# All heads of a local attention: q scaled on GpSimd, maxima subtracted on TensorE, two exponentials a tile

## The chip, the cores and the metric

The kernel runs on the 8 cores of one Trainium2 chip. The cores exchange nothing: each batch of the input is done by two of them, each on 640 tokens. The metric is the device time of the slowest core in microseconds (us); the time before is the median of 3 runs, 650.47 us (650.15 to 650.62).

## What is computed

A causal attention over 1024 tokens with a residual and a layer norm, then six layers of local attention and a gated feed-forward, then a last layer norm. The attention of a layer, which the change touches:

```python
q, k = l2norm(q) * qs, l2norm(k) * ksc            # over the 64 numbers of a head, 16 heads
q = q * cos * scale + rotate_half(q) * sin * scale
k = k * cos * inv + rotate_half(k) * sin * inv
sim = einsum('bhwie,bhwje->bhwij', q, k of this window and the one before) * 8.0
attn = softmax(where(mask, -max, sim), -1)         # windows of 32 tokens
out = (attn @ v) @ Wo
```

l2norm divides by the root of the sum of squares, and that factor is one number per token and head. It may be applied to q or, later, to the scores of that token and head.

## The kernel before

**Tiles and periods.** A core's 640 tokens are 5 tiles of 128 tokens (partitions); six layers make 30 tiles T. The program is written by hand for each engine: a loop over steps s calls pieces (small functions), each with its own offset, so that in one step a queue works on pieces of three or four neighbouring tiles. The order of the calls in this list is the order of the engine's queue. Waits are on semaphores that count tiles. In three of the five steps of a layer the pieces of a feed-forward chunk (two tiles, two tiles, one tile) stand among them: shift, mean, centre, squares, variance, deviation, diagonal, spread, normed, gain, low_part (its layer norm), up, gates, hidden, down, add_y. I call the stretch from one weighing on TensorE to the next a period; a layer has five.

**One tile's way.** TensorE multiplies the tile with the q, k and v weights, each split in two float32r parts, so three matmuls of 128x512 for a bank (project_k, project_q, values; L619 to L621). ScalarE squares q and k out of PSUM (L845, L850). VectorE multiplies with the rotary table into t1 and t2 (rotate, L1036 and L1040) and sums the squares by head (L1068, L1073). GpSimd adds t1 and t2 (add_k L481, add_q L485) and raises the sums to the power -1/2 (norm_k L472, norm_q L477), one number a head. k is scaled with it on VectorE (scale_k, L1086); q isn't. TensorE turns q and k (transposes, L598) into a ring of two PSUM banks that v, the probabilities p and the outputs o share; ScalarE copies them out (v also VectorE). For each half of 8 heads, a bank, TensorE puts the mask there (L655) and adds the 16 small products q k (scores, L659). VectorE takes the maximum by head (top, L1092) and multiplies it with the factor of q and -1 (bias, L1100). ScalarE computes the exponentials, one instruction a head, since scale and bias differ by head:

```python
for n in range(HALF * j, HALF * (j + 1)):                       # L893, 8 heads
    e = nc.scalar.activation(prob[:, n * DH:(n + 1) * DH], banks(4, 2)[:, n * DH:(n + 1) * DH], ACT.Exp,
                             bias=nb[:, T % 2, n:n + 1], scale=rn[:, T % 2, 0, n:n + 1])
```

VectorE sums and inverts (total L1111, inverse L1116), TensorE turns p and weighs v (weigh, L671) into the two banks of the scores, VectorE divides (share, L1122), TensorE turns o and multiplies with Wo (outputs, L680), VectorE adds the residual (add_x).

**What holds what.** There is one t1 for q: rotate_q0 of the next tile waits until both halves of q are turned. Scores of the next tile wait for share, as they use the banks that it reads. The mean, variance and spread of a chunk use bank 4, between the exponentials of one tile and its weighing. GpSimd also splits weights (L339, four pieces a layer) and does squares (L490) and deviation (L496) of the layer norm.

## Time and profile before

| what | us |
|---|---|
| median of 3 runs | 650.47 |
| the profiled execution | 648.95 |
| its span on the slowest core, core 4 | 647.1 |
| spans of the 8 cores | 643.1 to 647.1 |
| TensorE busy | 571.1 |
| weight loads of TensorE | 457.9 |
| ScalarE busy | 521.0 |
| VectorE busy | 513.5 |
| GpSimd busy | 410.2 |

Busy is the time that an engine's rows cover. The granted clock of TensorE is 1.00 in the windows of the steady part, and 0.965 to 0.978 in the mean of the cores. The trace has a row for each instruction: start, length, engine, line, what it writes and reads, and in brackets how long its engine stood idle before it and which engine's instruction ended that.

### The profile page before, as it was taken

The page shows a single profiled execution, that of the slowest core. Times are in us where ns is not written, and L with a number is a line of the kernel's source. Part 1 is how long each engine was busy: PE and PEld are TensorE (multiplying, and loading weights), DVE is VectorE, ACT ScalarE, POOL GpSimd, SP SyncE. Part 2 cuts the span into 40 slices and gives each one's busy share as a digit, 9 for nine tenths or more (in the row PEclk, how much of TensorE's full clock was granted, in tenths as well). Part 3 has the DMA queues.
Part 4 walks back from the last instruction along what each step waited for, and adds up shares of the span by engine and source line. Part 5 has one row for each costly group of instructions (what it writes and reads, how often), then busy time and mean ns, then how long its engine had stood idle before and what let it go on. Part 6 is the DMA issues. An engine that isn't in the chain of part 4 may idle for free.

```text
span 647.1 us, 18098 instructions; the slowest of 8 cores (643.1 to 647.1 us)
## 1 busy us (share of the span) xinstructions
PE 571.1 (88%) x6615; PEld 457.9 (71%) x6615; DVE 513.5 (79%) x932; ACT 521.0 (81%) x1115; POOL 410.2 (63%) x204
## 2 busy tenths in 40 slices
PE   5966799999998999999899999899999998998774
PEld 2644578778787777787687778687777786876663
DVE  0758988888897788988888988798988897988333
ACT  3614888989898989898989898999889888989621
POOL 7537777675785675875865876776776665755101
PEclk9978899999999999999999999999999999999985
DMA  8321434343433242433342432443332223221200
GB/s 224 90 83 42 103 84 104 78 104 88 120 96 81 75 108 68 123 96 78 88 110 71 124 82 72 110 102 101 96 90 47 66 67 92 67 68 36 49 1 21
DMA packets 34593, 55.11 MB, mean 85 GB/s; under 512 B 9806, under 2 KB 14156, under 8 KB 34508
## 3 DMA queue, kind: packets, MB, share of 16 engines
q1 hardware_dynamic: 31258, 50.45, 31.0%
q10 hardware_dynamic: 3250, 3.52, 2.1%
q8 instruction: 55, 0.90, 0.6%
q14 instruction: 30, 0.25, 0.1%
HBM read 22.14 MB, written 0.33 MB: 35 GB/s over the span
## 4 chain that ended last, share of the span: by engine, by line
PE 55%; ACT 18%; issue 11%; DVE 8%; POOL 6%; ACTq 1%; DMA 1%; SPq 0%; DVEq 0%; POOLq 0%
PE ps L598 14%; ACT prob L894 10%; PE ps L659 8%; PE ps L671 6%; PE ps L680 6%; POOL rn L472 4%; PE ps L619 3%; PE ps L620 3%; PE ps L621 3%; DVE on L1122 2%; PE ps L655 2%; PE ps L714 2%; ACT L894 2%; DVE t L1040 2%; PE ps L716 2%
## 5 line engine op out<-in xcount | busy, mean ns | idle before, releaser
L894 ACT ACTIVATE prob<-ps,nb,rn 128x64 f32<-128x64 f32 x480 | 148.9, 418 | 6.7 <-DVE nb L1100 6.0
L477 POOL TENSOR_TENSOR rn<-ss,half 128x16 f32<-128x16 f32 x30 | 87.2, 2906 | 35.1 <-DVE ss L1081 35.1
L485 POOL TENSOR_TENSOR t<-t 128x1024 f32<-128x1024 f32 x30 | 71.0, 2367 | 53.2 <-DVE t L1040 53.1
L472 POOL TENSOR_TENSOR rn<-ss,half 128x16 f32<-128x16 f32 x30 | 87.6, 2920 | 22.3 <-DVE ss L1077 21.3
L481 POOL TENSOR_TENSOR t<-t 128x1024 f32<-128x1024 f32 x30 | 72.7, 2422 | 38.3 <-DVE t L1040 38.3
L1036 DVE TENSOR_TENSOR t<-ps,rot 128x1024 f32<-128x1024 f32 x60 | 73.2, 1220 | 20.8 <-ACT sq L845 19.4
L598 PE MATMUL ps<-ident,t 128*128 128x128 f32 x480 | 72.8, 279 | 17.1 <-ACT vsb L874 9.3
L598 PEld LDWEIGHTS ps<-ident,t 128*128 128x128 f32 x480 | 54.0, 141 | 37.4 <-issue 24.4
L1040 DVE TENSOR_TENSOR t<-ps,rot 128x512 f32<-128x512 f32 x120 | 76.7, 681 | 0.0
L868 ACT COPY kpad<-ps 64x512 f32<-64x512 f32 x120 | 69.3, 577 | 2.5 <-PE ps L598 1.0
L659 PE MATMUL ps<-kpad,qT 128*32 128x128 f32 x1920 | 64.9, 276 | 0.0
L680 PE MATMUL ps<-oT,wo 128*128 128x128 f32 x480 | 60.5, 279 | 1.5 <-ACT oT L828 1.0
L619 PE MATMUL ps<-wqk_lo,xs_hi 128*128 128x512 f32 x120 | 57.0, 475 | 4.6 <-DVE xs_lo L1017 4.5
L671 PE MATMUL ps<-vbd,pT 128*32 128x128 f32 x1920 | 60.3, 279 | 0.7 <-DVE ysh L1159 0.7
L659 PEld LDWEIGHTS ps<-kpad,qT 128*32 128x32 f32 x1920 | 48.7, 109 | 16.3 <-issue 16.3
L671 PEld LDWEIGHTS ps<-vbd,pT 128*32 128x32 f32 x1920 | 52.1, 112 | 11.3 <-issue 10.3
L680 PEld LDWEIGHTS ps<-oT,wo 128*128 128x128 f32 x480 | 55.9, 192 | 5.3 <-issue 4.8
L1092 DVE TENSOR_REDUCE mx<-ps 128x8 f32<-128x512 f32 x60 | 41.3, 689 | 18.5 <-PE ps L659 18.5
L828 ACT COPY pT<-ps 128x512 f32<-128x512 f32 x60 | 33.5, 588 | 21.7 <-PE ps L598 15.6
L621 PE MATMUL ps<-wqk_hi,xs_hi 128*128 128x512 f32 x120 | 49.2, 410 | 0.0
L620 PE MATMUL ps<-wqk_hi,xs_lo 128*128 128x512 f32 x120 | 49.2, 410 | 0.0
L828 ACT COPY oT<-ps 128x512 f32<-128x512 f32 x60 | 32.7, 593 | 17.5 <-PE ps L598 17.5
(130 smaller groups left out, 1358.0 us busy)
## 6 DMA issues: line engine op xcount, KB each, us to landing
vbd<-vsb SPq DMA_DIRECT2D x480, 64.0 KB, 2.0
raw<-in_wqkv SPq DMA_DIRECT2D x18, 512.0 KB, 3.7
rot<-in_rot SPq DMA_DIRECT2D x6, 640.0 KB, 4.5
wo<-in_wo ACTq DMA_DIRECT2D x5, 512.0 KB, 4.2
raw<-in_w SPq DMA_DIRECT2D x6, 341.0 KB, 3.2
qk_sc<-in_qk_sc SPq DMA_DIRECT2D x6, 128.0 KB, 5.9
w<-in_w ACTq DMA_DIRECT2D x5, 128.0 KB
t<-in_xT SPq DMA_DIRECT2D x1, 512.0 KB, 4.1
```

The source lines that it names most:

```text
L472: nc.gpsimd.tensor_tensor(rn[:, T % 2, 1, :], ss[:, T % 2, 1, :], half[:, :], ALU.pow).then_inc(k_norm, 1)
L477: nc.gpsimd.tensor_tensor(rn[:, T % 2, 0, :], ss[:, T % 2, 0, :], half[:, :], ALU.pow).then_inc(q_norm, 1)
L481: nc.gpsimd.tensor_tensor(t1[:, 1, :], t1[:, 1, :], t2[:, 1, :], ALU.add).then_inc(k_added, 1)
L485: nc.gpsimd.tensor_tensor(t1[:, 0, :], t1[:, 0, :], t2[:, 0, :], ALU.add).then_inc(q_added, 1)
L598: mm = nc.tensor.transpose(ps[:, bank, m * P:(m + 1) * P], src[:, o:o + P], ident[:, :])
L619: nc.tensor.matmul(ps[:, bank, :], xs_hi[:, T % 2, :], lo, start=True, stop=False)
L659: mm = nc.tensor.matmul(ps[w * WIN:(w + 1) * WIN, 4 + j, (m % 4) * P:(m % 4 + 1) * P], qT[:, T % 2, m, w * WIN:(w + 1) * WIN], kpad[:, m, ...
L671: mm = nc.tensor.matmul(ps[w * WIN:(w + 1) * WIN, 4 + m // 4, (m % 4) * P:(m % 4 + 1) * P], pT[:, m, w * WIN:(w + 1) * WIN], vbd[:, T % 2, ...
L680: mm = nc.tensor.matmul(ps[:, 1, 0:P], wo[:, m, :], oT[:, m, :], start=(m == 0), stop=(m == PAIRS - 1))
L894: e = nc.scalar.activation(prob[:, n * DH:(n + 1) * DH], banks(4, 2)[:, n * DH:(n + 1) * DH], ACT.Exp, bias=nb[:, T % 2, n:n + 1], scale=r ...
L1036: nc.vector.tensor_tensor(by_head(t1[:, g, :]), src, cos, ALU.mult).then_inc(done, 1)
L1040: nc.vector.tensor_tensor(by_head(t2[:, g, :])[:, :, e:e + DH // 2], src[:, :, DH // 2 - e:DH - e], sin, ALU.mult).then_inc(done, 1)
```

## The change

For all heads, q is multiplied with its factor by GpSimd (scale_q) after the sum of t1 and t2 and ahead of its turns, which wait for q_ready now. The scores in PSUM are then complete but for the maximum. The maximum by head is written negated in float32r (nmax), and TensorE adds it to the scores in their bank with one matmul a half: the weights are an identity, the moving operand is nmax, each number read 64 times (lower). ScalarE then needs neither scale nor bias by head, and does 512 columns in one instruction. The bias pieces of VectorE go. The norms stay powers on GpSimd. One copy of the identity is added at the start of ScalarE. The lists of pieces are written in another order on all four engines.

```diff
-        mx = sb("mx", [P, 2, HEADS])
-        nb = sb("nb", [P, 2, HEADS])
+        identr = sb("identr", [P, P], F32R)
+        nmax = sb("nmax", [P, 2, HEADS], F32R)
...
                 def norm_q(T):
                     pool.wait_ge(q_low, T + 1)
-                    after(pool, exp_done, 2 * (T - 1))
+                    after(pool, q_ready, T - 1)
                     nc.gpsimd.tensor_tensor(rn[:, T % 2, 0, :], ss[:, T % 2, 0, :], half[:, :], ALU.pow).then_inc(q_norm, 1)
...
+                def scale_q(T):
+                    pool.wait_ge(q_added, T + 1)
+                    pool.wait_ge(q_norm, T + 1)
+                    nc.gpsimd.tensor_tensor(by_head(t1[:, 0, :]), by_head(t1[:, 0, :]), per_head(rn[:, T % 2, 0, :]), ALU.mult).then_inc(q_ready, 1)
...
                 def turn_q(T, j):
-                    pe.wait_ge(q_added, T + 1)
+                    pe.wait_ge(q_ready, T + 1)
                     turn("q", T, j, t1[:, 0, :])
...
+                def lower(T, j):
+
+                    if T == 0:
+                        pe.wait_ge(identr_ready, 1)
+                    pe.wait_ge(top_ready[j], T + 1)
+                    top = nmax[:, T % 2, HALF * j:HALF * (j + 1)]
+                    nc.tensor.matmul(ps[:, 4 + j, :], identr[:, :], per_head(top, HALF), start=False, stop=True,
+                                     skip_group_check=True).then_inc(lowered, 1)
...
                 nc.scalar.copy(vnat[:, :, :].rearrange("p k c -> p (k c)"), banks(6, 2)).then_inc(s1_v, 1)
+                nc.scalar.copy(identr[:, :], ident[:, :]).then_inc(identr_ready, 1)
...
                     after(act, turned["p"], 2 * T)
-                    act.wait_ge(nb_ready[j], T + 1)
+                    act.wait_ge(lowered, 2 * T + j + 1)
                     act.wait_ge(s1_pv, TILES)
-                    for n in range(HALF * j, HALF * (j + 1)):
-                        e = nc.scalar.activation(prob[:, n * DH:(n + 1) * DH], banks(4, 2)[:, n * DH:(n + 1) * DH], ACT.Exp,
-                                                 bias=nb[:, T % 2, n:n + 1], scale=rn[:, T % 2, 0, n:n + 1])
-                    e.then_inc(exp_done, 1)
+                    nc.scalar.activation(prob[:, j * 512:(j + 1) * 512], ps[:, 4 + j, :], ACT.Exp).then_inc(exp_done, 1)
...
                     dve.wait_ge(s_done, 2 * T + h + 1)
-                    after(dve, nb_ready[h], T - 1)
-                    nc.vector.tensor_reduce(mx[:, T % 2, HALF * h:HALF * (h + 1)], by_head(ps[:, 4 + h, :]), AX.X, ALU.max).then_inc(mx_ready[h], 1)
-
-                def bias(T, h):
-
-                    dve.wait_ge(q_norm, T + 1)
-                    after(dve, exp_done, 2 * (T - 1))
-                    dve.wait_ge(mx_ready[h], T + 1)
-                    heads = slice(HALF * h, HALF * (h + 1))
-                    nc.vector.scalar_tensor_tensor(out=nb[:, T % 2, heads], in0=mx[:, T % 2, heads], scalar=-1.0, in1=rn[:, T % 2, 0, heads],
-                                                   op0=ALU.mult, op1=ALU.mult).then_inc(nb_ready[h], 1)
+                    nc.vector.tensor_reduce(nmax[:, T % 2, HALF * h:HALF * (h + 1)], by_head(ps[:, 4 + h, :]), AX.X, ALU.max,
+                                            negate=True).then_inc(top_ready[h], 1)
...
                 for s in STEPS:
-                    at_tile(s - 34, values, 0)
-                    at_chunk(s - 34, down)
...
+                    at_tile(s - 18, scores, 0)
+                    at_tile(s - 19, turn_o, 0)
...
+                    at_tile(s - 18, lower, 0)
+                    at_tile(s - 19, outputs)
...
```

On GpSimd, in a period with a layer norm (rn is the factor: L472 that of k, L477 that of q; sqc and rstd are squares and deviation; t1 is q or k), before:

```order
L485 TENSOR_TENSOR t1<-t1,t2 128x1024 [waits q_parts]
L472 TENSOR_TENSOR rn<-ss,half 128x16 [waits k_ready,k_low]
L490 TENSOR_TENSOR sqc<-xc 128x256 [waits xc_ready]
L496 TENSOR_TENSOR rstd<-var,half 128x2 [waits diag_ready,var_ready]
L477 TENSOR_TENSOR rn<-ss,half 128x16 [waits exp_done,q_low]
```

and with the change:

```order
L485 TENSOR_TENSOR t1<-t1,t2 128x1024 [waits q_parts]
L472 TENSOR_TENSOR rn<-ss,half 128x16 [waits k_ready,k_low]
L495 TENSOR_TENSOR sqc<-xc 128x256 [waits xc_ready]
L501 TENSOR_TENSOR rstd<-var,half 128x2 [waits diag_ready,var_ready]
L477 TENSOR_TENSOR rn<-ss,half 128x16 [waits q_ready,q_low]
L490 TENSOR_TENSOR t1<-t1,rn 128x1024 [waits q_norm,q_added]
L481 TENSOR_TENSOR t1<-t1,t2 128x1024 [waits k_parts]
```

The power of q, which waited for exponentials of an earlier tile, now waits for its own product two tiles back, and the product stands behind it, ahead of the next tile's sum.

On TensorE, from the weighing (L671 before, L686 with the change) to the scores of the next tile, in a period without up-projection, before:

```order
L671 MATMUL ps<-vbd,pT 32x128 [waits exp_done,v_moved,p_copied]
L671 MATMUL ps<-vbd,pT 32x128 x31
L598 MATMUL ps<-ident,t1 128x128 [waits k_copied,q_added]
L598 MATMUL ps<-ident,t1 128x128 x3
L655 MATMUL ps<-maskw,identb 128x512 [waits k_copied,k_carried,q_copied,on_ready]
```

and with the change:

```order
L686 MATMUL ps<-vbd,pT 32x128 [waits exp_done,v_moved,p_copied]
L686 MATMUL ps<-vbd,pT 32x128 x31
L604 MATMUL ps<-ident,t1 128x128 [waits k_copied,q_ready]
L604 MATMUL ps<-ident,t1 128x128 x3
L604 MATMUL ps<-ident,t1 128x128 [waits k_copied,q_ready]
L604 MATMUL ps<-ident,t1 128x128 x3
L661 MATMUL ps<-maskw,identb 128x512 [waits k_copied,k_carried,q_copied,on_ready]
```

Both halves of q's turn now stand between weighing and scores; before it was one.

On TensorE, from the values of v to project_k (wv and wqk are the weights of v and of q and k), before:

```order
L621 MATMUL ps<-wv_hi,xs_hi 128x512
L598 MATMUL ps<-ident,t1 128x128 x4
L619 MATMUL ps<-wqk_lo1,xs_hi 128x512
L620 MATMUL ps<-wqk_hi1,xs_lo 128x512
L621 MATMUL ps<-wqk_hi1,xs_hi 128x512
```

and with the change:

```order
L627 MATMUL ps<-wv_hi,xs_hi 128x512
L676 MATMUL ps<-nmax,identr 128x512
L625 MATMUL ps<-wqk_lo1,xs_hi 128x512
L626 MATMUL ps<-wqk_hi1,xs_lo 128x512
L627 MATMUL ps<-wqk_hi1,xs_hi 128x512
```

The first half of q's turn has left this place, and the second lower (L676) has come; the first lower stands behind the scores, ahead of outputs.

## Rows read from the trace of the kernel before

**Rows 1.** The page's table: engine, busy us, share of the span, instructions.
```profile
PE 571.1 (88%) x6615; PEld 457.9 (71%) x6615; DVE 513.5 (79%) x932; ACT 521.0 (81%) x1115; POOL 410.2 (63%) x204
```
**Rows 2.** One layer by windows: stretch, us, busy us and instructions, clock, DMA.
```profile
317.35:411.44 94.09, 87.95 (x1080) 71.42 (x1079) 81.29 (x144) 85.03 (x183) 65.12 (x31) 1.00 0.37 94
```
**Rows 3.** TensorE's waits in that layer: us in all, times, longest.
```profile
PE ps L655 <- DVE on L1122: 1.9, 2, 0.9
PE ps L598 <- ACT vsb L874: 1.3, 3, 0.5
PE ps L619 <- DVE xs_lo L1017: 0.8, 2, 0.4
PE ps L694 <- POOL sqc L490: 0.7, 2, 0.4
PE ps L688 <- ACT prob L894: 0.5, 1, 0.5
PE ps L598 <- ACT pT L828: 0.5, 1, 0.5
PE ps L598 <- ACT prob L894: 0.4, 2, 0.2
```
**Rows 4.** Timeline of TensorE, variance to q's turn: start, length, idle before.
```profile
331.10 0.40 PE L620 MATMUL ps<-wqk_hi,xs_lo 128*128 128x512 f32 x1
331.34 0.40 PE L621 MATMUL ps<-wqk_hi,xs_hi 128*128 128x512 f32 x1
332.13 0.61 PE L694 MATMUL ps<-mean_c,sqc 128*128 128x1 f32 x4 [0.39 <-POOL sqc L490]
...
336.34 1.95 PE L671 MATMUL ps<-vbd,pT 128*32 128x128 f32 x64
338.23 0.66 PE L598 MATMUL ps<-ident,t 128*128 128x128 f32 x4
```
**Rows 5.** Groups of the whole run: busy us, mean ns, idle before.
```profile
L894 ACT ACTIVATE prob<-ps,nb,rn 128x64 f32<-128x64 f32 x480 | 148.9, 418 | 6.7 <-DVE nb L1100 6.0
L477 POOL TENSOR_TENSOR rn<-ss,half 128x16 f32<-128x16 f32 x30 | 87.2, 2906 | 35.1 <-DVE ss L1081 35.1
L485 POOL TENSOR_TENSOR t<-t 128x1024 f32<-128x1024 f32 x30 | 71.0, 2367 | 53.2 <-DVE t L1040 53.1
...
L828 ACT COPY pT<-ps 128x512 f32<-128x512 f32 x60 | 33.5, 588 | 21.7 <-PE ps L598 15.6
```
**Rows 6.** Timeline of all engines from a weighing to the next scores.
```profile
357.63 0.38 PE L671 MATMUL ps<-vbd,pT 128*32 128x128 f32 x5
...
357.95 0.66 PE L598 MATMUL ps<-ident,t 128*128 128x128 f32 x4
...
358.25 1.23 DVE L1122 TENSOR_TENSOR on<-ps,rden 128x1024 f32<-128x1024 f32 x1
...
359.54 0.39 PE L655 MATMUL ps<-maskw,identb 128*128 128x512 bf16 x1 [0.93 <-DVE on L1122]
...
359.86 1.08 PE L659 MATMUL ps<-kpad,qT 128*32 128x128 f32 x32
```
**Rows 7.** Timeline of GpSimd beside the stretch of Rows 4.
```profile
331.46 0.61 POOL L490 TENSOR_TENSOR sqc<-xc 128x256 f32<-128x256 f32 x1
333.35 0.70 POOL L496 TENSOR_TENSOR rstd<-var,half 128x2 f32<-128x2 f32 x1 [1.27 <-DVE var L1145]
334.02 2.90 POOL L477 TENSOR_TENSOR rn<-ss,half 128x16 f32<-128x16 f32 x1
```
**Rows 8.** Timelines: the table's scaling beside GpSimd's sum, and alone.
```profile
66.82 2.36 POOL L485 TENSOR_TENSOR t<-t 128x1024 f32<-128x1024 f32 x1 [0.55 <-DVE t L1040]
...
68.46 2.08 DVE L345 TENSOR_TENSOR rot<-rot,qk_sc 128x1280 f32<-128x1280 f32 x1
...
346.51 1.48 DVE L345 TENSOR_TENSOR rot<-rot,qk_sc 128x1280 f32<-128x1280 f32 x1
```

More of the change, by code:

```diff
@@ L193, in build @@
         PIECE_STEP = {K_PIECE: -4, Q_PIECE: -3, W1_PIECE: -2, V_PIECE: 0}
-        STEPS = range(-3, ALL + 86)
+        STEPS = range(-3, ALL + 123)
         def tile_at(s, behind):
@@ L740, in _ @@
                 for s in STEPS:
-                    at_tile(s - 34, values, 0)
-                    at_chunk(s - 34, down)
-                    at_tile(s - 34, values, 1)
-                    at_chunk(s - 33, mean)
-                    at_tile(s - 34, turn_q, 0)
-                    at_tile(s - 33, project_k)
-                    at_chunk(s - 33, variance)
-                    at_tile(s - 35, turn_p, 0)
-                    at_tile(s - 35, turn_p, 1)
-                    at_tile(s - 33, project_q, 0)
@@ new lines, in _ @@
+                    at_chunk(s - 17, down)
+                    at_tile(s - 17, values, 0)
+                    at_tile(s - 17, values, 1)
+                    at_chunk(s - 16, mean)
+                    at_tile(s - 18, lower, 1)
+                    at_tile(s - 16, project_k)
+                    at_chunk(s - 16, variance)
+                    at_tile(s - 18, turn_p, 0)
+                    at_tile(s - 18, turn_p, 1)
+                    at_chunk(s - 19, last_turn)
+                    at_tile(s - 16, project_q, 0)
@@ L766, in _ @@
+                    at_tile(s - 17, turn_k, 0)
+                    at_tile(s - 17, turn_k, 1)
+                    at_chunk(s - 16, spread)
+                    at_tile(s - 16, project_q, 1)
+                    at_tile(s - 18, weigh)
+                    at_tile(s - 17, turn_q, 0)
+                    at_tile(s - 17, turn_q, 1)
                     if s == -3:
                         rest_of_first()
+                    at_chunk(s - 16, up, 0)
+                    at_chunk(s - 16, up, 1)
             @block.scalar
@@ L938, in _ @@
[L938 to L948 removed]
+                    at_tile(s - 23, copy_p, 0)
@@ new lines, in _ @@
+                    at_tile(s - 23, copy_p, 1)
+                    at_tile(s - 21, square_k)
+                    at_tile(s - 22, copy_k, 0)
+                    at_chunk(s - 21, gain)
+                    at_tile(s - 22, copy_k, 1)
+                    at_tile(s - 21, square_q)
+                    at_tile(s - 22, copy_q, 0)
+                    at_tile(s - 20, fetch_one_of, 1)
+                    at_tile(s - 22, copy_q, 1)
+                    at_chunk(s - 21, gates, 0)
+                    at_tile(s - 23, copy_o, 0)
@@ L950, in _ @@
+                    at_tile(s - 23, copy_o, 1)
+                    at_weights(s - 21, round_weights, Q_PIECE)
+                    at_chunk(s - 21, gates, 1)
+                    at_chunk(s - 21, gates, 2)
+                    at_tile(s - 22, exps, 0)
+                    at_tile(s - 21, carry_k)
+                    at_tile(s - 20, fetch_one_of, 0)
             @block.vector
@@ L1206, in _ @@
                 for s in STEPS:
-                    at_tile(s - 45, top, 0)
-                    at_tile(s - 44, rotate_q1)
-                    at_tile(s - 45, bias, 0)
-                    at_chunk(s - 44, hidden, 0)
-                    at_chunk(s - 73, last_sum)
-                    at_chunk(s - 44, hidden, 1)
-                    at_tile(s - 45, top, 1)
-                    at_tile(s - 44, sum_k)
-                    at_chunk(s - 44, hidden, 2)
-                    at_tile(s - 41, next_rot)
@@ L1217, in _ @@
-                    at_tile(s - 46, add_x)
-                    at_tile(s - 44, floor_k)
+                    at_chunk(s - 57, add_y)
+                    at_tile(s - 56, fetch_one_of, 2)
+                    at_tile(s - 57, floor_q)
+                    at_chunk(s - 56, shift)
+                    at_tile(s - 56, fetch_one_of, 3)
+                    at_tile(s - 56, fetch_one_of, 1)
+                    at_tile(s - 56, fetch_one_of, 4)
+                    at_tile(s - 56, fetch_one_of, 0)
+                    at_chunk(s - 56, centre)
@@ new lines, in _ @@
+                    at_tile(s - 57, copy_v, 1)
+                    at_tile(s - 57, scale_k)
+                    at_chunk(s - 56, add_eps)
+                    at_chunk(s - 97, last_sum)
+                    at_tile(s - 58, total)
+                    at_chunk(s - 56, diagonal)
+                    at_tile(s - 53, next_rot)
+                    at_tile(s - 58, inverse)
+                    at_chunk(s - 56, normed)
+                    at_tile(s - 56, rotate_k0)
+                    at_tile(s - 56, rotate_k1)
@@ new lines, in _ @@
+                    at_chunk(s - 56, low_part)
+                    at_tile(s - 58, share)
+                    at_tile(s - 56, rotate_q0)
+                    at_tile(s - 56, rotate_q1)
+                    at_tile(s - 57, top, 0)
+                    at_tile(s - 56, sum_k)
+                    at_tile(s - 57, top, 1)
+                    at_chunk(s - 56, hidden, 0)
+                    at_chunk(s - 56, hidden, 1)
+                    at_tile(s - 56, floor_k)
+                    at_chunk(s - 56, hidden, 2)
@@ L1239, in _ @@
[L1239 to L1244 removed]
+                    at_tile(s - 58, add_x)
 def first_token(half):
```

114 lines of the change are left out of this document (31 added, 83 removed).

## The prediction

> **What bounds the kernel now.** I read the page's table of engines first [rows 1]: TensorE is busy for 88% of the span, ScalarE and VectorE for about 80% each. No engine can be named the bound from that, so the middle of the run is read by itself. The windows of the trace give one layer, five tiles, of the steady part [rows 2]: 94.09 us, in which TensorE is busy for 87.95, ScalarE for 85.0, VectorE for 81.3 and GpSimd for 65.1. Three queues are nearly full, so what counts is how they wait for one another, and TensorE is the one with the least room: its idle time is 6.1 us a layer. The list of its waits in that layer names nearly all of it, 13 stops of 0.2 to 0.9 us [rows 3].
>
> That list understates a stop, since the end of a matmul's row is modelled. In a product of 512 columns the next matmul starts 0.23 us after the last, while its row is 0.40 us long [rows 4]. So a stop costs about 0.17 us more than it shows: the variance starts 0.79 us after the matmul ahead of it, and its row shows 0.39 idle. With 0.17 for each of the 13, the stops are 6.1 + 2.2 = 8.3 us a layer. Counted instead from each group's start to the next over the whole layer, against what the same step takes where nothing waits, they are 9.1; the rest are stops so short that no idle time shows. TensorE issues for 85 to 86 us of the 94.
>
> **The change, part by part.**
>
> *ScalarE.* 16 exponentials of 418 ns a tile, 148.9 us in all [rows 5], become two of 128x512. The nearest row is the copy of 128x512 out of PSUM, 588 ns [rows 5], so a tile costs 1.2 us instead of 148.9 / 30 = 5.0: 19 of ScalarE's 85 us a layer. None of it counts by itself: it counts through the stops that end on ScalarE.
>
> *VectorE.* The two small bias instructions a tile (128x8) go; the maximum keeps its size and is written negated. Costed at nothing: VectorE waits for others in every tile.
>
> *GpSimd.* One product of 128x1024 a tile is added. The nearest row is its own sum of the same size, 2367 ns [rows 5]; I take 2.4 us. Bounds: the power, 2906 ns, above; 2.36 below. It is 12 us a layer on an engine at 65 of 94, so the engine has the time. What counts is that q's turns now wait for it.
>
> *TensorE.* Two matmuls of 128x512 a tile are added, ten a layer. Bounds: 0.23 us each, like a product inside a group [rows 4], and 0.32, the mask's matmul of the same shape with an identity as weights, from its start to the next start [rows 6]. I take 0.28, since it stands alone between other weights like the mask but has the products' type: **+2.8 us a layer** (2.3 to 3.2).
>
> *The stops that go,* from [rows 3], each with its 0.17, against the new lists:
> - The scores wait for the divided output of the tile before (L655 on L1122): 1.9 us in two stops, 2.2 whole. The division starts 0.24 us after the weighing's end, behind the reciprocal, and takes 1.23 [rows 6]; meanwhile TensorE has one half of q's turn, 0.45 us. Now both halves stand there, 0.87, and the reciprocal is done long before. Each stop shrinks from 1.1 to 0.55: -1.1.
> - q's first turn stood behind the values and waited for ScalarE's copy of v, 1.3 in three stops, 1.8 whole. It now stands behind the weighing; in its old place are the second lower and project_k, which need no bank of that ring: -1.8.
> - The variance waited for the squares, 1.0 whole: on GpSimd they start behind k's power. With the mean ahead of the second lower and all of project_k, 1.5 us, behind it, squares of 0.61 us [rows 7] are done in time: -1.0.
> - The mean (0.67), k's second turn (0.67) and the turn of the probabilities (0.74) waited for exponentials, or for copies queued behind them: -2.1.
> - project_k waited for xs_lo, 1.1 whole. Two of its tiles still need the feed-forward sum of the layer before, which stands ahead of it on VectorE; about 0.3 each stays: -0.5.
> - Of the short stops, 0.8, I take half: -0.4.
>
> Together -6.9 us a layer.
>
> *The stop that comes.* In three of five periods a layer norm lies in the loop, and there GpSimd has, in order: power of k, squares, deviation, power of q, and now the product with q. In the period shown, the deviation starts at 333.35, q's power at 334.02, and it ends at 336.92 [rows 7]; the product would end 2.4 later, at 339.3. TensorE, from the variance at 332.13, reaches the weighing at 336.34 and q's turn at 338.23 [rows 4]: the new list puts the same steps between the two. So the turn would wait 1.1 us. k's scaling no longer stands between variance and deviation on VectorE, which gives 0.2 back: 0.9, three times, **+2.7 us a layer**. In the two other periods squares and deviation are missing, and so is their wait for the variance: q's power starts earlier, and I count no stop. Queued behind q's turn is the up-projection, then the scores; the scores' own stop is hidden under them there, as before.
>
> Sum for a layer: -6.9 + 2.8 + 2.7 = -1.4 us. 28 of the 30 tiles run in such layers, 5.6 of them: -8 us. At the ends I count nothing: the first tile's q comes some 2 us later, and the last tile's exponentials, 148.9 / 60 = 2.5 us a half, shrink by about as much. The profiled execution took 648.95 us (span 647.1, 1.9 around it), 0.2% under the median of 650.47, so the difference is taken from the median: **643 us**.
>
> **Where GpSimd and VectorE meet.** The scaling of the rotary table, both inputs in SBUF, takes 1.48 us when GpSimd stands still, and 2.08 us where GpSimd's sum, started earlier, is in its last 0.7 us [rows 8]. So the new product can hold VectorE up. By the lists it meets mainly the rotations and the division, which read PSUM and one SBUF tensor, and my sum has nothing for it; if 0.6 us were met in each of the three periods and reached TensorE, it would add 1.8 a layer, 10 us in all, and the gain would be gone. The Trainium skill, page "SBUF — State Buffer", section "Who interferes with whom", says that a VectorE instruction with two SBUF inputs contends with a GpSimd instruction that reads SBUF; the row agrees.
>
> **The rivals.**
>
> *A. GpSimd's chain becomes the bound (slower).* One mechanism: q's product ends later than I work out, and TensorE waits at q's first turn. In the three periods with a layer norm there is no margin, so each 1 us there costs 3 us a layer, 17 us in all; 0.5 us of delay eats the gain. A product as long as the power (+0.5) gives 651, no change; one held up besides by VectorE's scaling of k, 1.2 us, gives 643 + 20 = 663. For it: the 0.9 us above, and the 2.08 of [rows 8]. Against: GpSimd's sums keep within 2.36 to 2.50 us on the trace.
>
> *B. TensorE is the bound already (slower).* If the old stops only move to other places, the 2.8 us a layer are simply added: +16, 666 us. It decides if less than 5.5 of the 9 us of stops go. Against it: each stop of [rows 3] has a named cause, and the new list moves or removes it. The Trainium skill, page "Perfetto Trace Analysis", section "Identifying the Most-Contended Engine", would optimise the engine with the highest occupancy first, and for TensorE judge by the share of weight loads. By the first, this change loads the wrong engine; by the second, 71.4 of 94.1 us here [rows 2], there is room.
>
> *C. More goes than I count (faster).* If q's turn, the scores and project_k find their inputs ready in nearly all periods, TensorE's issue time remains: 85.5 + 2.8 = 88.3, -5.8 a layer, 618 us; half-way is 630. For it: ScalarE falls to 66 of 94 us. Against: the wait for q's product does not depend on ScalarE.
>
> **How the numbers follow.** My forecast of 643 us has 0.58; with the bounds of its terms (the matmul 0.23 to 0.32, the product 2.36 to 2.9) its own range is 640 to 654. A has 0.17, B 0.10, C 0.15. A measurement of this kernel can tell about 0.2%, 1.3 us, from no change. Faster by more: 0.51 of my 0.58, and C, 0.66. Within: 0.07 of mine and 0.02 of A, 0.09. Slower: the rest of A, and B, 0.25. The range that leaves out 2 in 10 goes from 625, most of C, to 659, into A.
>
> **What would show it.** Right: ScalarE's busy time falls by some 110 us; TensorE has a new wait for the product on GpSimd, three times a layer, 0.5 to 1 us idle each; it no longer waits for the copy of v, for squares or for exponentials; the scores' wait for the division is about half; a layer takes some 92.7 us. Wrong: a product longer than 2.9 us or a wait for it over 1.5 us (A), the old stops still there under other names (B), or a layer under 90 us (C).

## The result, and the profile after

The changed kernel takes 628.12 us (median of 4 runs, 627.89 to 628.61) against 650.31 of the kernel before beside it: a ratio of 0.9661 (95% interval 0.9647 to 0.9674), 22 us faster. The forecast was 643 us, 7.5 faster: the sign was right, the size a third of what came. The time lies in the range of 625 to 659. Now and then one die runs an execution at a lower granted clock; the times here and below leave such executions out. The profiled execution took 628.61, against 648.95 before: 20.3 less. The page's table of engines, as in [rows 1]:

```profile
PE 567.3 (91%) x6675; PEld 469.9 (75%) x6675; DVE 505.2 (81%) x872; ACT 413.0 (66%) x696; POOL 467.0 (75%) x234
```

ScalarE fell by 108 us, GpSimd rose by 57, TensorE is as busy as before. One layer by windows (stretch, us, busy us and instructions of TensorE, its weight loads, VectorE, ScalarE, GpSimd, clock, DMA share, GB/s):

```profile
216.67:307.09 90.42, 87.52 (x1090) 73.70 (x1089) 79.84 (x135) 67.67 (x115) 74.64 (x36) 1.00 0.38 98
```

90.42 us against the 94.09 of [rows 2]: 3.7 less, where 1.4 were forecast. Times 5.6 that is 20.6, so nearly all of the gain lies in the layers, as forecast. All layers below are these same five tiles; the next layer of this trace is 91.06, with a wait of 0.9 for the move of v. TensorE's waits in the layer shown, as in [rows 3] (us in all, times, longest):

```profile
PE ps L604 <- POOL t L490: 1.3, 3, 0.7
PE ps L661 <- DVE on L1128: 0.8, 2, 0.4
PE ps L625 <- DVE xs_lo L1032: 0.5, 2, 0.3
PE ps L686 <- DMA vbd<-vsb: 0.3, 1, 0.3
```

With 0.17 for each of the 8 stops that is 2.9 + 1.4 = 4.3 us, against 8.3 before. The waits for the copy of v, for squares and for exponentials are gone. The scores (L661) still wait 0.8 in two stops, 1.1 whole, as worked out; project_k (L625) 0.8 whole; new are the product on GpSimd (L604), 1.8 whole in the three periods with a layer norm (0.25, 0.69 and 0.37 idle each, where 0.5 to 1 was forecast), and the move of v (L686), 0.5. The groups behind the terms (busy us, mean ns, idle before):

```profile
L485 POOL TENSOR_TENSOR t<-t 128x1024 f32<-128x1024 f32 x30 | 71.1, 2369 | 19.8 <-DVE t L1055 19.7
...
L490 POOL TENSOR_TENSOR t<-t,rn 128x1024 f32<-128x1024 f32 x30 | 57.1, 1904 | 4.6 <-POOL rn L477 0.4
...
L911 ACT ACTIVATE prob<-ps 128x512 f32<-128x512 f32 x60 | 35.9, 598 | 23.1 <-PE ps L676 22.8
```

The product (L490) takes 1904 ns, not the 2.4 us that I took from the sum (L485, 2369), and less than my lower bound of 2.36. The exponentials (L911) take 598 ns, as the copy that stood for them. GpSimd in one period with a layer norm, with the variance on TensorE:

```profile
229.81 0.61 POOL L495 TENSOR_TENSOR sqc<-xc 128x256 f32<-128x256 f32 x1 [0.48 <-DVE xc L1146]
...
230.71 0.50 PE L709 MATMUL ps<-mean_c,sqc 128*128 128x1 f32 x4
...
231.66 0.70 POOL L501 TENSOR_TENSOR rstd<-var,half 128x2 f32<-128x2 f32 x1 [1.23 <-DVE var L1151]
...
232.33 2.90 POOL L477 TENSOR_TENSOR rn<-ss,half 128x16 f32<-128x16 f32 x1
```

and the end of that chain, on the same clock, beside weighing (L686) and q's turn (L604):

```profile
235.13 1.95 PE L686 MATMUL ps<-vbd,pT 128*32 128x128 f32 x64 [0.26 <-DMA vbd<-vsb]
...
235.37 1.90 POOL L490 TENSOR_TENSOR t<-t,rn 128x1024 f32<-128x1024 f32 x1
...
237.33 0.87 PE L604 MATMUL ps<-ident,t 128*128 128x128 f32 x6 [0.25 <-POOL t L490]
```

The order is the one forecast: the deviation waits for the variance, then power, then product, and q's turn starts 0.06 us after the product's end. It stands 0.3 us there, not 0.9: the product is 0.5 shorter.

### The profile page after: what moved, and what is told of

It is laid out like the page before. It is cut to its first block, busy times and chain, and to the rows that moved or that the text cites. A ratio compares the mean times of both kernels' runs of the same rounds, so it can differ in the third digit from the quotient of the medians.

```text
span 626.8 us, 17685 instructions; the slowest of 8 cores (623.7 to 626.8 us)
## 1 busy us (share of the span) xinstructions
PE 567.3 (91%) x6675; PEld 469.9 (75%) x6675; DVE 505.2 (81%) x872; ACT 413.0 (66%) x696; POOL 467.0 (75%) x234
## 4 chain that ended last, share of the span: by engine, by line
PE 44%; POOL 22%; DVE 16%; issue 13%; ACT 2%; DMA 1%; SPq 1%; DVEq 0%; POOLq 0%
PE ps L604 9%; POOL rn L477 7%; POOL rn L472 7%; PE ps L665 6%; POOL t L490 5%; PE ps L695 4%; DVE t L1055 3%; PE ps L686 3%; PE ps L625 3%; PE ps L740 3%; PE ps L627 2%; PE ps L626 2%; DVE t L1051 2%; PE ps L729 2%; DVE ss L1083 2%
## 5 line engine op out<-in xcount | busy, mean ns | idle before, releaser
L472 POOL TENSOR_TENSOR rn<-ss,half 128x16 f32<-128x16 f32 x30 | 87.3, 2910 | 19.4 <-DVE ss L1092 17.8
L477 POOL TENSOR_TENSOR rn<-ss,half 128x16 f32<-128x16 f32 x30 | 87.1, 2904 | 9.8 <-DVE ss L1096 9.8
L485 POOL TENSOR_TENSOR t<-t 128x1024 f32<-128x1024 f32 x30 | 71.1, 2369 | 19.8 <-DVE t L1055 19.7
L604 PE MATMUL ps<-ident,t 128*128 128x128 f32 x480 | 64.2, 276 | 8.4 <-POOL t L490 7.9
L604 PEld LDWEIGHTS ps<-ident,t 128*128 128x128 f32 x480 | 53.6, 141 | 20.3 <-POOL t L490 12.3
L665 PE MATMUL ps<-kpad,qT 128*32 128x128 f32 x1920 | 64.9, 276 | 0.0
L625 PE MATMUL ps<-wqk_lo,xs_hi 128*128 128x512 f32 x120 | 54.2, 451 | 11.2 <-DVE xs_lo L1032 11.2
L686 PEld LDWEIGHTS ps<-vbd,pT 128*32 128x32 f32 x1920 | 52.4, 112 | 13.6 <-issue 13.6
L686 PE MATMUL ps<-vbd,pT 128*32 128x128 f32 x1920 | 60.3, 279 | 2.5 <-DMA vbd<-vsb 1.4
L665 PEld LDWEIGHTS ps<-kpad,qT 128*32 128x32 f32 x1920 | 48.8, 109 | 16.3 <-issue 16.3
L490 POOL TENSOR_TENSOR t<-t,rn 128x1024 f32<-128x1024 f32 x30 | 57.1, 1904 | 4.6 <-POOL rn L477 0.4
L695 PEld LDWEIGHTS ps<-oT,wo 128*128 128x128 f32 x480 | 58.2, 192 | 1.6 <-issue 0.9
L695 PE MATMUL ps<-oT,wo 128*128 128x128 f32 x480 | 58.5, 275 | 0.7 <-ACT oT L846 0.7
L846 ACT COPY pT<-ps 128x512 f32<-128x512 f32 x60 | 32.3, 591 | 36.0 <-PE ps L604 35.8
L846 ACT COPY oT<-ps 128x512 f32<-128x512 f32 x60 | 32.2, 590 | 30.2 <-PE ps L604 30.2
L911 ACT ACTIVATE prob<-ps 128x512 f32<-128x512 f32 x60 | 35.9, 598 | 23.1 <-PE ps L676 22.8
L1106 DVE TENSOR_REDUCE nmax<-ps 128x8 fp32r<-128x512 f32 x60 | 41.2, 686 | 10.8 <-PE ps L665 9.8
```

The lines of the kernel that those rows point to most:

```text
L472: nc.gpsimd.tensor_tensor(rn[:, T % 2, 1, :], ss[:, T % 2, 1, :], half[:, :], ALU.pow).then_inc(k_norm, 1)
L477: nc.gpsimd.tensor_tensor(rn[:, T % 2, 0, :], ss[:, T % 2, 0, :], half[:, :], ALU.pow).then_inc(q_norm, 1)
L485: nc.gpsimd.tensor_tensor(t1[:, 0, :], t1[:, 0, :], t2[:, 0, :], ALU.add).then_inc(q_added, 1)
L490: nc.gpsimd.tensor_tensor(by_head(t1[:, 0, :]), by_head(t1[:, 0, :]), per_head(rn[:, T % 2, 0, :]), ALU.mult).then_inc(q_ready, 1)
L604: mm = nc.tensor.transpose(ps[:, bank, m * P:(m + 1) * P], src[:, o:o + P], ident[:, :])
L625: nc.tensor.matmul(ps[:, bank, :], xs_hi[:, T % 2, :], lo, start=True, stop=False)
```

## Experiments

Times are medians; the ratio is to the kernel before, run beside each (650.3 to 651.3 us, 649.5 in the last row); the layer is of the slowest core's trace, and a neighbouring layer mostly differs from it by up to 0.6, so differences of layers are read beside the times. The changed kernel is 0.9661.

| kernel | us | ratio (95%) | layer |
|---|---|---|---|
| e1_no_product | 622.1 | 0.956 (0.953 to 0.958) | 89.25 |
| e2_long_product | 711.6 | 1.093 (1.090 to 1.095) | 105.67 |
| e3_16_exps | 631.2 | 0.970 (0.967 to 0.972) | 90.91 |
| e4_no_lower | 624.5 | 0.959 (0.957 to 0.961) | 89.32 |
| e5_16_exps_scaled | 682.2 | 1.049 (1.047 to 1.051) | 99.56 |
| e6_lists_alone | 709.0 | 1.088 (1.084 to 1.092) | 104.65 |
| e7_operations_alone | 699.2 | 1.074 (1.071 to 1.078) | 103.18 |
| e8_weigh_first | 633.4 | 0.974 (0.971 to 0.976) | 91.22 |
| f1_split_power | 635.2 | 0.977 (0.974 to 0.979) | 91.94 |
| f2_half_product | 623.6 | 0.959 (0.957 to 0.961) | 89.53 |
| f3_half_division | 628.2 | 0.966 (0.963 to 0.968) | 90.43 |
| f4_all_three | 635.3 | 0.977 (0.974 to 0.979) | 92.02 |
| g1_no_first_lower | 622.6 | 0.956 (0.955 to 0.958) | 89.34 |
| g2_no_second_lower | 627.7 | 0.964 (0.963 to 0.966) | 90.39 |
| g3_division_copy | 637.2 | 0.979 (0.977 to 0.981) | 91.82 |
| h1_lower_at_values | 658.5 | 1.013 (1.010 to 1.016) | 96.20 |

### What the product costs

**e1_no_product**

```diff
-                    after(pool, q_ready, T - 1)
+                    after(pool, q_added, T - 1)
...
-                    at_tile(s - 81, scale_q)
...
-                    pe.wait_ge(q_ready, T + 1)
+                    pe.wait_ge(q_added, T + 1)
```

> Leaves out the product of q with its factor (the scores are then not scaled by q's norm); q's turns wait for the sum only; all else as in the changed kernel (628.1 us). Theory 1, the product's end sets TensorE's new stop: the three stops between weighing and q's turn in a layer (0.32, 0.76, 0.44 us over the unstopped 0.20) go, 1.5 us a layer, times 5.6 layers = 8.4 us: 620 us (618 to 622). Rival, another wait takes its place (division, spread, xs_lo): 626 to 628.

Measured: 622.1 us, 1.2 us a layer less: theory 1, somewhat less than it said. TensorE's waits:

```profile
PE ps L664 <- DVE on L1127: 1.4, 2, 0.7
PE ps L624 <- DVE xs_lo L1031: 0.5, 2, 0.3
```

The product's stops, 1.8 whole, are gone, and the scores' wait has grown from 0.8 to 1.4: a third of what q's turn no longer waits, the scores now wait for the division.

**e2_long_product**

```diff
-                    nc.gpsimd.tensor_tensor(by_head(t1[:, 0, :]), ..., ALU.mult).then_inc(q_ready, 1)
+                    nc.gpsimd.tensor_tensor(by_head(t1[:, 0, :]), ..., ALU.mult).then_inc(q_scaled, 1)
+                    pool.wait_ge(q_scaled, T + 1)
...
+                    one = ones[:, :].rearrange("p (o c) -> p o c", o=1).broadcast_to([P, INNER // P, P])
+                    q = t1[:, 0, :].rearrange("p (o c) -> p o c", c=P)
+                    nc.gpsimd.tensor_tensor(q, q, one, ALU.mult).then_inc(q_ready, 1)
```

> The changed kernel with a second product of q behind the first, 128x1024 with ones, a tile of 128 numbers read eight times. Duration: 2.37 us like GpSimd's sum, if the factor's operand (one number read 64 times) is what makes the first product take 1.90; 1.90 if the multiplication is quicker than the addition. Theory 1, the product is on the path in the three periods with a layer norm and has 1.4 us to spare in a fourth: with 2.37 a layer gains 3 x 2.4 + 1.0 = 8.2 us, times 5.6 = 46: 674 us; with 1.90 it is 6.2 and 35: 663 us. Rival, GpSimd has room elsewhere and TensorE is the bound: under 640 us.

Measured: 711.6 us, 83 above the changed kernel, nearly twice theory 1. The groups on GpSimd:

```profile
L497 POOL TENSOR_TENSOR t<-t,ones 128x1024 f32<-128x1024 f32 x30 | 71.6, 2385 | 2.4
...
L491 POOL TENSOR_TENSOR t<-t,rn 128x1024 f32<-128x1024 f32 x30 | 57.1, 1903 | 4.3
```

Both are multiplications of 128x1024. With a second operand read from one place to the next (L497) it takes as long as the sum; with one number read 64 times (L491) 0.48 us less. So the way the operand is read made my row the wrong one, not the operation. (The two also cut the columns differently, 8 x 128 and 16 x 64; that was not tried by itself.) The Trainium skill, page "GPSIMD Engine Reference", section "3.1 Elementwise — side-by-side cycle accounting", puts a tensor_tensor at about 2.6 cycles an element, since two inputs share the read port, and gives 4497 ns as measured for an addition of 2048 float32 elements; half of that, 2.25 us, is an estimate for 1024. The sum here, 2.37, roughly agrees; the product with the repeated number, 1.90, lies below it, and there the measurement decides.

By the estimate below, the rest of the 83 us is the clock. A layer has 15.2 us more, not the 8.2 of the chain, while the stops for the product grow from 1.3 in three to 9.6 in four, about those 8.2. One of them, of 3.03 us, begins at 301.35; its row, and the windows around it (columns as above; the last but two is the granted clock):

```profile
304.38 1.31 PE L611 MATMUL ps<-ident,t 128*128 128x128 f32 x8 [3.03 <-POOL t L497]
```

```profile
304.00:305.00 1.00, 0.62 (x6) 0.63 (x7) 0.00 (x0) 0.00 (x0) 1.00 (x2) 1.00 0.32 80
305.00:306.00 1.00, 1.00 (x8) 1.00 (x7) 0.10 (x1) 0.81 (x2) 1.00 (x1) 0.55 0.52 127
306.00:307.00 1.00, 1.00 (x7) 1.00 (x7) 1.00 (x1) 0.42 (x2) 1.00 (x2) 0.50 0.07 16
...
311.00:312.00 1.00, 1.00 (x7) 1.00 (x6) 1.00 (x2) 0.40 (x1) 0.27 (x1) 0.53 0.00 0
312.00:313.00 1.00, 1.00 (x27) 0.68 (x29) 0.34 (x1) 0.88 (x3) 0.00 (x0) 1.00 0.00 0
```

TensorE stands until 304.38; within about 1 us of its restart the clock is granted at 0.50, the 1.2 GHz level, and it stays there into the last stretch but one, some 7 us. The three periods in which that happens have a mean clock of 0.93, 0.86 and 0.93 over 23.8, 24.6 and 23.8 us, the two others 1.00. What is missing from 1.00, times the length, is 1.7 + 3.4 + 1.7 = 6.8 us, an estimate that takes TensorE as the limit there; 7.0 were to be explained. The layer of the changed kernel, with stops up to 0.7, has 1.00 throughout.

### What the maxima on TensorE cost

**e4_no_lower, g1_no_first_lower, g2_no_second_lower**

```diff
-                    at_tile(s - 18, lower, 0)
-                    at_tile(s - 18, lower, 1)
...
-                    act.wait_ge(lowered, 2 * T + j + 1)
+                    act.wait_ge(top_ready[j], T + 1)
```

(the last two leave out one of the lines each, and keep the wait for the other).

> The changed kernel without the matmuls that add the negated maxima; the exponentials wait for the maxima only (they are taken of the scores as they stand). Theory 3, TensorE pays for each from start to start, 0.27 for the first of a tile and 0.33 for the second, 3.0 us a layer, and nothing hides it: times 5.6 = 17: 611 us. Rival, the time given back turns into longer waits for the product or the division: over 620 us.

> The changed kernel without the first lower of each tile (its half of the exponentials waits for the maximum only). Theory 6, of the two lowers only the first costs TensorE anything: with both gone (e4_no_lower) the step to outputs fell by 0.21 us in every period, five times a layer: 1.05 us, times 5.6 = 6: 622 us. Rival, both cost their start-to-start time, 0.27 and 0.33, and e4_no_lower gave the rest away elsewhere: 628 - 5 x 0.27 x 5.6 / 2, no clear half: 624 to 626 us.

> The changed kernel without the second lower of each tile. Theory 6, it costs nothing: in two periods project_k waits for xs_lo right behind it and waits as much longer, and in the three others the product behind the mean starts as much later as the lower took (0.36 instead of 0.14 and 0.30, and 1.50 instead of 1.40): 627 to 629 us. Rival, it costs its 0.30 to 0.40 in the three periods with a mean: 1.1 us a layer, times 5.6 = 6: 622 us.

Measured: the layers are 89.32, 89.34 and 90.39 us against 90.42. The first lower costs 1.1 us a layer, the second nothing, and both together no more than the first: theory 6, and theory 3 (both from start to start, 611 us) fails. By the timeline of TensorE (start, length), the changed kernel from the last scores (L665) over lower (L676) and outputs (L695) to the values (L625):

```profile
224.17 1.08 PE L665 MATMUL ps<-kpad,qT 128*32 128x128 f32 x32
225.18 0.48 PE L676 MATMUL ps<-nmax,identr 128*128 128x512 f32 x1
225.50 1.95 PE L695 MATMUL ps<-oT,wo 128*128 128x128 f32 x16
227.20 0.47 PE L625 MATMUL ps<-wv_lo,xs_hi 128*128 128x512 f32 x1
```

and without the first lower:

```profile
222.27 1.08 PE L665 MATMUL ps<-kpad,qT 128*32 128x128 f32 x32
223.28 2.05 PE L695 MATMUL ps<-oT,wo 128*128 128x128 f32 x16
225.09 0.48 PE L625 MATMUL ps<-wv_lo,xs_hi 128*128 128x512 f32 x1
```

3.03 us against 2.82: the lower adds 0.21. It moves outputs back by 0.32, from 1.01 behind the scores' start to 1.33, but outputs behind it then take 0.11 less to the values, 1.70 instead of 1.81. The second: without it, project_k's wait for xs_lo in two periods grows from 0.5 to 0.9 us in all, and from a mean of one tile to its variance 1.74 us pass instead of 1.84, as the product behind the mean starts later.

**h1_lower_at_values**

```diff
-                    at_tile(s - 18, lower, 0)
                     at_tile(s - 19, outputs)
                     at_chunk(s - 17, down)
+                    at_tile(s - 18, lower, 0)
                     at_tile(s - 17, values, 0)
```

> f2_half_product (623.6 us) with the first lower behind outputs and the feed-forward's last product, right ahead of the values, where a float32r product follows, as it does behind the second lower. Theory 6, a lower between a float32 group and a float32r product costs nothing, as the product's own late start hides it: the 1.05 us a layer of the first lower go, 6 us: 618 us. Rival, the first half of the exponentials, some 1.8 us later, holds up ScalarE's copy of v or the probabilities: 623 us or more.

Measured: 658.5 us, 35 above f2_half_product and 1.3% above the kernel before. The rival came, by work that it did not name. Timeline around one first lower (L679), with ScalarE's exponentials (L914) and the first of its two roundings of x (L839), and TensorE's longest wait:

```profile
274.03 0.46 PE L679 MATMUL ps<-nmax,identr 128*128 128x512 f32 x1
...
274.66 0.60 ACT L914 ACTIVATE prob<-ps 128x512 f32<-128x512 f32 x1 [1.80 <-PE ps L679]
...
275.67 0.29 ACT L839 CAST xs_hi<-xT 64x128 fp32r<-64x128 f32 x1
...
276.31 0.28 DVE L1034 TENSOR_TENSOR xs_lo<-xT,xs_hi 64x128 fp32r<-64x128 f32 x1 [1.14 <-ACT xs_hi L840]
```

```profile
PE ps L628 <- DVE xs_lo L1035: 4.6, 4, 2.1
```

ScalarE waits 1.80 us for the lower, and what stands behind the exponentials in its queue, above all the rounding of x for the next tile, waits too; xs_lo (L1034) follows, and project_k waits for it 4.6 us a layer, against 0.5 in f2_half_product. The place saved nothing either: lower and values together take 0.2 us more than the values alone (1.70 from their start to the mean, against 1.47 in the changed kernel).

### Lists and operations

**e3_16_exps and e5_16_exps_scaled**

```diff
-                    nc.scalar.activation(prob[:, j * 512:(j + 1) * 512], ps[:, 4 + j, :], ACT.Exp).then_inc(exp_done, 1)
+                    for n in range(HALF * j, HALF * (j + 1)):
+                        e = nc.scalar.activation(prob[:, n * DH:(n + 1) * DH], banks(4, 2)[:, n * DH:(n + 1) * DH], ACT.Exp)
+                    e.then_inc(exp_done, 1)
```

(e5_16_exps_scaled adds bias=nil[:, n:n + 1], scale=ones[:, n:n + 1]).

> The changed kernel, lists and all, with the exponentials as 16 instructions of 128x64 a tile again instead of two of 128x512 (no scale, no bias, same result). ScalarE gets its 19 us a layer back, 86 of 90. Theory 2, the old stops went because ScalarE has room: those that ended on ScalarE come back, 3.9 us a layer, times 5.6 = 22: 650 us. Rival, the new lists removed them and ScalarE's room is worth little: 628 to 633 us.

> The changed kernel with 16 exponentials of 128x64 a tile, each with a scale (ones) and a bias (zeros) read by partition, as before; same result. In e3_16_exps one without the two took 251 ns and not the 418 of before, so ScalarE's old load was not back; here it should be, 5.0 us a tile against 1.2. Theory 2, the old stops went because ScalarE has room, and the new lists lean on the short exponentials: the second half of a tile, 2.5 us instead of 0.6, ends after TensorE wants the probabilities, some 1.3 us in each of the five periods, 6.5 us a layer, times 5.6 = 36: 650 to 670 us. Rival, the lists removed the stops whatever ScalarE has to do: 628 to 635 us. If one takes 251 ns again, the scale and bias are not what made it 418.

Measured: 631.2 and 682.2 us. One exponential of each:

```profile
L912 ACT ACTIVATE prob<-ps 128x64 f32<-128x64 f32 x480 | 62.2, 251 | 22.7 <-PE ps L676 22.3
```

```profile
L917 ACT ACTIVATE prob<-ps,nil,ones 128x64 f32<-128x64 f32 x480 | 148.6, 414 | 17.6 <-PE ps L678 16.4
```

The first run told little of ScalarE's room: 16 exponentials without scale and bias are 2.1 us a tile, not 5.0. The Trainium skill, page "ScalarE: Activation LUTs", section "What ACT_TABLE_LOAD costs", says that each operand read by partition adds about 93 ns to an activation. The two rows differ by 163 ns with two such operands, 186 by that figure (an estimate), so the trace agrees roughly. The second run restores the old length, and the layer is 9.1 us longer. TensorE's waits (part of the list):

```profile
PE ps L606 <- ACT prob L917: 5.4, 5, 1.8
PE ps L627 <- DVE xs_lo L1040: 2.5, 3, 1.1
```

All five turns of the probabilities wait for exponentials, 1.1 us on the mean, and xs_lo comes late too. The new lists lean on the short exponentials, more than theory 2 said.

**e6_lists_alone and e7_operations_alone**: pieces of the one kernel in the lists of the other, for e7 with the moves that its expectation names.

> The operations of the kernel before (16 exponentials with scale and bias, no product of q on GpSimd, no maxima on TensorE) in the lists of the changed kernel, each bias piece right behind its maximum. Theory 4, the lists alone removed the stops: no wait for the product (-1.2 us a layer by e1_no_product) and no lower (-1.1 by e4_no_lower): 615 to 628 us. Theory 2, the lists need the short exponentials: TensorE waits for the probabilities in most periods: 645 us or more.

> The operations of the changed kernel in the lists of the kernel before, with the moves that it can't run without: both turns of q behind the weighing and their two copies together, the product behind q's power, the first lower ahead of outputs, the second behind the mean. Theory 4, the lists carry the gain: of the stops of before, those for the copy of v (1.8 us a layer), half of the scores' (1.1) and those for exponentials (1.4) go, the product (1.2) and lower (1.1) come: -2.0, times 5.6 = -11: 639 us or more. Theory 2, the lighter ScalarE carries it: 625 to 632 us.

Measured: 709.0 and 699.2 us, both far slower than the kernel before. Theory 2 has the first and theory 4 the second, and neither has both. TensorE's longest waits in e6_lists_alone:

```profile
PE ps L605 <- ACT prob L902: 4.4, 3, 1.8
PE ps L695 <- DVE ysh L1142: 3.8, 2, 2.0
```

and in e7_operations_alone:

```profile
PE ps L604 <- POOL t L490: 4.6, 5, 1.4
PE ps L625 <- DVE xs_lo L1032: 2.8, 3, 1.1
```

In the first the exponentials are late (L605), and VectorE's shift, for which the mean waits (L695); in the second the product of q (L604) and xs_lo (L625). Part of both losses is the clock, granted at 0.97 in these layers against 1.00 before: by the estimate used above, 3.1 us of the 10.6 and 9.1 by which they are longer. So no share of the gain belongs to the lists or to the operations: each half alone loses 7 to 9% against the kernel before. A list is fitted to the durations in it. That holds for these two mixtures; others were not tried.

### Can the rest of the stops go?

**f2_half_product, f1_split_power**

```diff
+                def scale_q(T, j):
+                    heads = slice(HALF * j, HALF * (j + 1))
...
-                    pe.wait_ge(q_ready, T + 1)
+                    pe.wait_ge(q_ready, 2 * T + j + 1)
```

```diff
...
+                    at_tile(s - 81, norm_q, 0)
                     at_chunk(s - 80, deviation)
-                    at_tile(s - 81, norm_q)
+                    at_tile(s - 81, norm_q, 1)
```

> The changed kernel with q's product in two instructions of 8 heads; q's first turn waits for the first half only. The first half is worked out at 0.95 to 1.2 us (half of 1.90, and a start of its own), so it ends 0.7 to 0.95 us before the whole did, and the second ends up to 0.25 after it, with its turn 0.42 later. Theory 1: the three stops of 0.32, 0.76 and 0.44 us shrink to about 0.1, 0.4 and 0.1, 0.9 us a layer, 5 us in all: 623 us. Rival, a half costs as much as the whole, or the scores then wait as much longer for the division: 627 us or more.

> The changed kernel with q's power in two instructions of 128x8, the first between squares and deviation, where GpSimd stands 1.23 us, the second behind the deviation. A power of 2 columns took 0.70 us and one of 16 took 2.90, so one of 8 is worked out at 1.64: the product ends 0.85 us earlier in the periods with a layer norm, and 0.4 later in the others, which have 1.4 to spare. Theory 1, the product's stop: gone in all three periods, as in e1_no_product: 6 to 7 us less than the changed kernel's 628, 622 us. Rival, the deviation, 0.4 us later, holds up the spread, or the division is late instead: 626 to 629 us.

Measured: 623.6 us for the halves of the product, theory 1. Of the kernels that leave nothing out it is the fastest here, 0.7% faster than the changed one and 4.1% than the one before. Its product, and TensorE's wait for it:

```profile
L491 POOL TENSOR_TENSOR t<-t,rn 128x512 f32<-128x512 f32 x60 | 61.3, 1043 | 4.3
```

```profile
PE ps L607 <- POOL t L491: 0.2, 1, 0.2
```

A half takes 1.04 us; the product's stop is 0.2 instead of 1.3. The halves of the power: 635.2 us.

```profile
L478 POOL TENSOR_TENSOR rn<-ss,half 128x8 f32<-128x8 f32 x60 | 110.6, 1852 | 9.8 <-DVE ss L1098 9.8
```

```profile
PE ps L718 <- DVE sqc L1159: 0.9, 2, 0.4
PE ps L731 <- DVE xn_lo L1172: 0.8, 1, 0.8
```

The product's wait is gone, as theory 1 says, but a power of 8 columns takes 1.85 us, not the 1.64 worked out from 2 and 16, so two cost 0.8 more than one; the deviation comes late, and the spread (L718) and the up-projection (L731) wait. The rival.

**e8_weigh_first, f3_half_division, g3_division_copy**

```diff
-                    at_tile(s - 16, project_q, 1)
-                    at_tile(s - 18, weigh)
+                    if feed_forward_at(s - 16) is None:
+                        at_tile(s - 18, weigh)
+                        at_tile(s - 16, project_q, 1)
...
```

```diff
...
-                    at_tile(s - 58, share)
+                    at_tile(s - 58, share, 0)
+                    at_tile(s - 58, share, 1)
```

```diff
+                    at_tile(s - 22, copy_q, 0)
                     at_tile(s - 21, square_q)
-                    at_tile(s - 22, copy_q, 0)
```

> The changed kernel; in the two periods of a layer without a layer norm in the loop TensorE weighs v ahead of q's second projection, not behind it, so that the projection (0.78 us) stands between the weighing and q's turns and the division runs beside it. Theory 5, what is left of the scores' stop (0.55 us whole, twice a layer) goes: 1.1 us a layer, times 5.6 = 6: 622 us. Rival, the weighing, 0.78 us earlier, waits for the copy of the probabilities or of v instead, or q's rotation comes later and the product with it: 627 us or more.

> The changed kernel with the division of a tile's output in two instructions of 8 heads, one bank each; the first scores and the first turn of o wait for the first half only. A half is taken at 0.68 us, as the rotation of 128x512, so it ends 0.88 us after the weighing, and the two turns of q between take 0.87. Theory 5, the rest of the scores' stop (0.55 whole, in two periods of a layer) goes: 1.1 us a layer, 6 us in all: 622 us. Rival, as in e8_weigh_first VectorE's queue sets when the division runs, and 0.14 us more a tile there costs as much: 626 us or more.

> f3_half_division with ScalarE's copy of the first half of q's turn ahead of q's squares, not behind them. In f3_half_division the scores started 0.1 us after that copy, not after the division, so two waits end within 0.2 us of each other. Theory 7, with both out of the way the scores' stop goes: up to 6 us, 622 us. Rival, q's squares, now behind the weighing, come 1 us later, and with them q's rotation, its sum and the product: 633 us or more.

Measured: 633.4, 628.2 and 637.2 us: theory 5 and theory 7 fail. In f3_half_division, from q's squares on ScalarE (L868) to the scores (L661):

```profile
257.53 1.02 ACT L868 ACTIVATE sq<-ps 128x1024 f32<-128x1024 f32 x1
...
257.86 1.29 DVE L1129 TENSOR_TENSOR on<-ps,rden 128x512 f32<-128x512 f32 x2
...
258.45 1.07 ACT L846 COPY qT<-ps 128x512 f32<-128x512 f32 x2
...
259.13 0.38 PE L661 MATMUL ps<-maskw,identb 128*128 128x512 bf16 x1 [0.37 <-issue]
```

The first half of the division ends at about 258.5, yet the scores start at 259.13: the first of the two copies of q's turn (L846), 0.58 us each, ends only then, as it stands behind the squares. In the changed kernel division and first copy end within 0.1 us of each other, at 257.42 and 257.38 (a copy is 0.58), so taking one away gains nothing:

```profile
256.20 1.22 DVE L1128 TENSOR_TENSOR on<-ps,rden 128x1024 f32<-128x1024 f32 x1
...
256.80 1.07 ACT L846 COPY qT<-ps 128x512 f32<-128x512 f32 x2
...
257.48 0.39 PE L661 MATMUL ps<-maskw,identb 128*128 128x512 bf16 x1 [0.39 <-DVE on L1128]
```

In g3_division_copy the copy comes first, as soon as its half is turned. Two of TensorE's waits there:

```profile
PE ps L661 <- issue: 0.7, 2, 0.3
...
PE ps L676 <- DVE nmax L1106: 0.3, 1, 0.3
```

The scores still wait 0.7 in two stops, against 0.8: turn and copy, one after the other, are as long. The squares come 1.4 us later behind the weighing, 0.91 of it ScalarE's idling ahead of the copy, and q's rotation with them. What that costs, 9 us against f3_half_division, lies behind the scores of the same two periods: the second scores, the first lower (L676, for its maximum) and the mean start later there, some 0.7 us a period. In e8_weigh_first the squares wait for the later projection, the copy behind them, and the scores' wait grows from 0.8 to 2.1.

**f4_all_three**

> The three together: q's power, q's product and the division in halves. Theories 1 and 5 add up if the stops lie in different periods, as they do: 628 - 7 - 6 = 615 us. Rival, what is left ends on another wait (xs_lo, the move of v) as soon as these go: 619 to 623 us.

Measured: 635.3 us, as f1_split_power alone, and the longest waits are the same: 1.0 us for the up-projection, 0.9 for the spread. The late deviation sets the time.

## Why the prediction was wrong in size

By its own sum: -6.9 (stops that go) + 2.8 (lower) + 2.7 (the product's stop) = -1.4 us a layer; measured -3.7.

- **The product's stop, +2.7, is +1.2.** The chain was right; its last link was not. The nearest row of the same size was the sum, and I set 2.36 us as the lower bound, though one operand is a number read 64 times. With 1.90 instead of 2.4 three stops lose 0.5 each, 1.5 in all: 2.7 - 1.5 = 1.2. That e1_no_product also gives 1.2 is in part luck: the stops are 1.8 whole (0.4, 0.9 and 0.5), and without them the scores wait 0.6 longer. The sum took each stop at its full length, with no wait behind it that takes over.
- **Lower, +2.8, is +1.1.** I counted each from its start to the next start. The step behind it gives back part of that (0.21 is left of 0.32), and where TensorE stands soon after anyway, the lower costs nothing: g1_no_first_lower and g2_no_second_lower.
- **The stops that go, -6.9, are about -6.0** (3.7 + 1.1 + 1.2, by difference). By the lists of waits it is 8.3 - (4.3 - 1.8) = 5.8. The stops for v's copy, squares and exponentials went as forecast; xs_lo kept 0.8 instead of 0.6, and v's move to the weighing, 0.5, was not foreseen.
- **The scores' stop** halved, to the 0.55 worked out, but only half of the reason was seen: with q's turns moved ahead of the scores, the copy of the turn ends with the division, and with the copy first 0.7 us in two stops stays (g3_division_copy).
- **ScalarE and VectorE** went as said: 108 us less, and nothing. That ScalarE's room counts only through the stops holds; e5_16_exps_scaled shows how much it carries, 54 us.
- **VectorE beside GpSimd:** only low_part shows it: 284 ns before and 762 now for 128x128, 417 and 522 for 128x256. Without the product (e1_no_product) they are 826 and 413, so the product lengthens the larger one, and the smaller one is long without it. No wait of TensorE in the layer ends on it; leaving it out of the sum was right.
- **Rivals.** A and B did not come. The time is that of C's half-way case, 630, but not by its reason: q's turn does still wait for the product in three periods.

So the steps that failed are the two added costs, 3.2 us a layer too high together; the stops that go were put 0.9 too high, and by luck the two errors cancel in part. Both came from taking a duration for a cost: of a near row for another operand, and of an instruction in a place where others would have waited.

## What to carry to other kernels

Where an order of pieces is fitted by hand, operations and order are one change: judged apart, both halves of this one lose. Price an added instruction by what the step behind it would have done in its place, not by its length, and take its duration from a row with the same operands, not only the same size. Before a stop is removed, look for a second wait that ends beside it: here the division and the copy of q's turn.

## What was not expected of the hardware

- GpSimd's tensor_tensor of 128x1024 in float32: 1.90 us with a second operand that repeats a number 64 times, 2.37 to 2.45 with a full one. Its power: 0.70 us for 2 columns, 1.85 for 8, 2.90 for 16.
- A stop of TensorE of 3.03 us was followed by some 7 us at the granted clock of 0.50; stops up to 0.7 us in a layer were not. The longest stop alone does not tell: e5_16_exps_scaled has stops up to 1.8 us and a layer at 1.00, e7_operations_alone stops up to 1.4 and a layer at 0.97.
- ScalarE's exponential of 128x64: 251 ns, and 414 with scale and bias read by partition.
